# A two-layer fused block on one core: counts by transpose, the first normalised rows on ScalarE, and new instruction orders on all five queues

## The chip, the cores and the metric

The kernel runs on one core of one Trainium2 chip. The metric is device time in microseconds. Three runs of the kernel before gave 139.61, 140.84 and 141.25 us, median 140.84.

## What is computed

The input x is 2 x 1024 tokens of 128 values. With LN(v) = (v - mean) / sqrt(var + 1e-5):

```
n       = LN(x)
normed  = n * rsqrt(max(sum(n*n), 1e-12))
count   = sum over the sequence of relu(normed @ normed^T)     (one number per token)
c       = softplus(count * W1 + b1)                          (128 values per token)
x       = x + LN(concat(n, c) @ W2)
m       = LN(x)
h       = silu(m @ w1 * s1) * (m @ w2 * s2)                  (512 values)
h       = gelu(h @ h1 * hs1);  h = gelu(h @ h2 * hs2)        (512 values)
x       = x + LN(h @ w3 * s3)
```

The input has the shape (2, 1024, 128), so the similarity runs inside each sequence of 1024 tokens. All products are to be good to float32.

## The kernel before

**Tiling.** The 2048 tokens are four groups g = 0 to 3 of 512 (GW), each four tiles of 128 (GT). Two groups make a batch b of 1024 tokens (BG = 2). Tokens lie on partitions for the layer norms and on the free dimension for the FFN, so each group is transposed twice on TensorE: n_transpose(g) for the similarity, a_transpose(g) for the FFN. Float32 accuracy is kept by splitting a value into a float16 high part and a float16 low part: n_hi and n_lo, sp_hi and sp_lo, a_hi and a_lo, and for the hidden layers he/ho_hi and he/ho_lo. High parts are made by ScalarE, low parts by VectorE.

**Stages.** (1) ln0(g) on VectorE, root(g) on ScalarE, inverse_root(g) on VectorE, then the normalised rows, n_rows(g): groups 0 and 1 on VectorE (L979), groups 2 and 3 on GpSimd (L351). (2) similarity(b, i): for each of 8 row tiles of a batch, six products of 512 columns fill two PSUM banks; relu_sums on ScalarE (L406) reads them and accumulates a sum per token in `rows`. Tile n + 2 waits until n has been read. (3) counter(g) on TensorE (L673) spreads the four count columns of a group over 128 partitions; z_size, z_positive, softplus_exp and softplus_ln on ScalarE and softplus_sum, softplus_hi and softplus_low on VectorE make the softplus. (4) attn_data(g) and attn_counter(g) are the two halves of the product with W2, with scale_data(g) on VectorE between them; attn_moments(g), residual(g), moments2(g) and norm2(g) follow, with GpSimd's rstd_pow(1, g) and rstd_pow(2, g) between (a power of -1/2 over 4 columns, L338), and for groups 2 and 3 shift(g) on GpSimd and norm2(g) on ScalarE. (5) a_high(g) and a_low(g); up(g, m) on TensorE, silu(g, m) on ScalarE, gate(g, m) on VectorE, up_hi and gate_low; hidden(layer, g, m) on TensorE, 8 products of 512 columns each, with gelu (two ScalarE passes) and hid_low on VectorE; down(g), ffn_out, ffn_moments, result.

**Weights.** They come as float32 in four loads (up_in, h1_in, h2_in, w3_in), all issued by SP at the start. ScalarE casts up and h1 (weights_high(0) to (2), weights_scaled(1) and (2), 1024 columns each), VectorE h2 and w3 (weights_high(3) to (5)). weights_low and weights_rest on VectorE serve a path for general weights: weights_rest finds whether any weight has low bits, flag_total and flag_out turn that into a flag, and TensorE reads the flag before the FFN. With these inputs the flag is zero and the low weights are not used.

**What sets the order.** Nothing is planned at run time. Each engine executes one list of calls written out by hand, in order, and semaphores tie the lists together. An instruction that waits holds up everything behind it in its own list. So a place in a list is a priority. ScalarE also holds one table of functions at a time; preload_act_table_set loads another.

TensorE runs keep_busy products on zeros at the start (16 and then 2).

## Time and profile before

| | before |
|---|---|
| runs, us | 139.61, 140.84, 141.25 |
| the profiled execution's own time, us | 139.06 |
| its span, first to last instruction, us | 137.3 |
| granted TensorE clock, mean | 0.969 |
| busy: TensorE, VectorE, ScalarE, GpSimd, us | 121.5, 119.4, 106.2, 23.8 |
| instructions | 2416 |

The span is what the profile covers; 1.76 us of the profiled execution lie around it. PE is TensorE, DVE VectorE, ACT ScalarE, POOL GpSimd, SPq the queue of SyncE. In a timeline a line gives start and length in microseconds, the engine, the line of the kernel, the operation and its tiles, and in brackets how long the engine had been idle and what ended that. Instructions on one engine overlap a little, so the distance from one start to the next says more than the length.

### The profile page before, as it was taken

The page shows a single profiled execution, that of the slowest core. Times are in us where ns is not written, and L with a number is a line of the kernel's source. Part 1 is how long each engine was busy: PE and PEld are TensorE (multiplying, and loading weights), DVE is VectorE, ACT ScalarE, POOL GpSimd, SP SyncE. Part 2 cuts the span into 40 slices and gives each one's busy share as a digit, 9 for nine tenths or more (in the row PEclk, how much of TensorE's full clock was granted, in tenths as well). Part 3 has the DMA queues.
Part 4 walks back from the last instruction along what each step waited for, and adds up shares of the span by engine and source line. Part 5 has one row for each costly group of instructions (what it writes and reads, how often), then busy time and mean ns, then how long its engine had stood idle before and what let it go on. Part 6 is the DMA issues. An engine that isn't in the chain of part 4 may idle for free.

```text
span 137.3 us, 2416 instructions
## 1 busy us (share of the span) xinstructions
PE 121.5 (89%) x756; PEld 64.6 (47%) x756; DVE 119.4 (87%) x386; ACT 106.2 (77%) x185; POOL 23.8 (17%) x40
## 2 busy tenths in 40 slices
PE   6978999999972999997998999999999999999800
PEld 2333375653461356442445446645644444778600
DVE  0979899998988999979997999999999984988880
ACT  3137899999999789998759769888797777857720
POOL 2010830004342300220070440000000340003000
PEclk9999999999998699999999999999999999999975
DMA  4899300000000000000000000000000000210102
GB/s 158 246 315 403 106 0 5 0 0 2 0 5 0 0 0 0 2 0 0 0 5 0 0 0 0 5 0 0 0 5 5 0 0 0 99 54 20 61 5 81
DMA packets 3757, 5.43 MB, mean 40 GB/s; under 512 B 416, under 2 KB 1824, under 8 KB 3744
## 3 DMA queue, kind: packets, MB, share of 16 engines
q1 hardware_dynamic: 3744, 5.25, 11.5%
q8 instruction: 8, 0.13, 0.4%
q14 instruction: 5, 0.04, 0.1%
HBM read 4.20 MB, written 1.05 MB: 38 GB/s over the span
## 4 chain that ended last, share of the span: by engine, by line
PE 45%; DVE 23%; ACT 16%; issue 5%; POOL 5%; DMA 2%; DVEq 0%; POOLq 0%
PE ps_two L730 14%; PE ps_two L733 14%; POOL rstd L338 5%; DVE stats L950 4%; PE ps_up L730 3%; ACT silu_f L479 3%; PE ps_up L733 3%; ACT relu_sink L413 2%; DVE x L1033 2%; DMA x<-data 2%; PE ps_up L661 2%; DVE mv L953 2%; DVE nrm L983 2%; ACT ho_hi L491 2%; DVE ho_lo L1080 1%
## 5 line engine op out<-in xcount | busy, mean ns | idle before, releaser
L338 POOL TENSOR_TENSOR rstd<-base,neg_half 128x4 f32<-128x4 f32 x11 | 16.2, 1477 | 88.0 <-DVE base L960 88.0
L730 PE MATMUL ps_two<-he_hi,w_hi 128*128 128x512 f16 (+1 forms) x80 | 25.4, 336 | 0.3
L733 PE MATMUL ps_two<-he_lo,w_his 128*128 128x512 f16 (+1 forms) x80 | 25.4, 337 | 0.0
L730 PE MATMUL ps_two<-ho_hi,w_hi 128*128 128x512 f16 x64 | 24.2, 379 | 0.8 <-DVE ho_lo L1080 0.8
L733 PE MATMUL ps_two<-ho_lo,w_his 128*128 128x512 f16 x64 | 24.3, 379 | 0.0
L506 ACT ACTIVATE gelu_f<-ps_two,colk 128x512 f32<-128x512 f32 (+1 forms) x36 | 22.8, 634 | 0.0
L413 ACT ACTIVATE relu_sink<-ps_up 128x1024 f32<-128x1024 f32 x16 | 16.3, 1022 | 1.4 <-PE ps_up L663 1.2
L502 ACT ACTIVATE ho_hi<-ps_two,colk 128x512 f16<-128x512 f32 (+1 forms) x20 | 12.0, 599 | 6.5 <-PE ps_two L733 6.3
L730 PE MATMUL ps_up<-a_hi,w_hi 128*128 128x512 f16 x32 | 13.1, 409 | 3.9 <-DVE a_lo L1057 3.5
L502 ACT ACTIVATE he_hi<-ps_two,colk 128x512 f16<-128x512 f32 x16 | 11.0, 684 | 4.7 <-PE ps_two L733 4.7
L1052 DVE CUSTOM_DVE_ANT_0 ho_lo<-gelu_f,ho_hi 128x512 f16<-128x512 f32 (+1 forms) x20 | 11.2, 581 | 2.8 <-ACT gelu_f L506 2.7
L733 PE MATMUL ps_up<-a_lo,w_hi 128*128 128x512 f16 x32 | 13.0, 405 | 0.0
L661 PE MATMUL ps_up<-n_hi 128*128 128x512 f16 x32 | 12.2, 381 | 0.8 <-DVE n_lo L990 0.6
L1074 DVE SCALAR_TENSOR_TENSOR gate_f<-ps_up,colk,silu_f 128x512 f32<-128x512 f32 x16 | 11.8, 750 | 0.5 <-ACT silu_f L479 0.2
L662 PE MATMUL ps_up<-n_lo,n_hi 128*128 128x512 f16 x32 | 12.1, 379 | 0.0
L663 PE MATMUL ps_up<-n_hi,n_lo 128*128 128x512 f16 x32 | 12.1, 379 | 0.0
L730 PEld LDWEIGHTS ps_two<-he_hi,w_hi 128*128 128x128 f16 x80 | 7.8, 97 | 7.5 <-issue 2.1
L730 PEld LDWEIGHTS ps_two<-ho_hi,w_hi 128*128 128x128 f16 x64 | 6.2, 97 | 10.1 <-issue 3.9
L1052 DVE CUSTOM_DVE_ANT_0 he_lo<-gelu_f,he_hi 128x512 f16<-128x512 f32 x16 | 10.5, 685 | 0.6 <-ACT gelu_f L506 0.6
L491 ACT ACTIVATE ho_hi<-gate_f 128x512 f16<-128x512 f32 x16 | 9.8, 629 | 1.3 <-PE ps_two L806 0.7
L1080 DVE SCALAR_TENSOR_TENSOR ho_lo<-ho_hi,gate_f 128x512 f16<-128x512 f16 x16 | 10.4, 685 | 0.1
L733 PEld LDWEIGHTS ps_two<-he_lo,w_his 128*128 128x128 f16 x80 | 7.8, 98 | 5.4
(129 smaller groups left out, 246.3 us busy)
## 6 DMA issues: line engine op xcount, KB each, us to landing
wf<-h_w SPq DMA_DIRECT2D x2, 1024.0 KB, 9.4
x<-data SPq DMA_DIRECT2D x4, 256.0 KB, 3.3
wf<-up_w SPq DMA_DIRECT2D x1, 512.0 KB, 5.3
out<-x SPq DMA_DIRECT2D x2, 256.0 KB, 2.0
out<-x SPq DMA_DIRECT2D x4, 128.0 KB, 1.7
wf<-w_w SPq DMA_DIRECT2D x1, 256.0 KB, 10.7
aw<-attn_w SPq DMA_DIRECT2D x1, 128.0 KB, 3.9
ident<-identity SPq DMA_DIRECT2D x1, 64.0 KB, 3.1
```

Of the source, the lines that this page charges most:

```text
L338: nc.gpsimd.tensor_tensor(rstd[:, n - 1, g], base[:, n - 1, g], neg_half[:, 0:GT], ALU.pow).then_inc(rstd_ready[n], 1)
L413: nc.scalar.activation(relu_sink[:, n % 2], pair, ACT.Relu, accum_out=rows[:, b, i:i + 1]).then_inc(relu_done, 1)
L491: nc.scalar.activation(ho_hi[:, g % BG, m], gate_tile(n), ACT.Copy, scale=1.0 / LO_SCALE).then_inc(up_hi_ready, 1)
L502: nc.scalar.activation(dst[:, g % BG, m, half_cols(h)], src, ACT.Gelu, scale=scale[:, m:m + 1]).then_inc(hid_hi_ready, 1)
L506: nc.scalar.activation(gelu_f[:, n % 4, half_cols(h)], src, ACT.Gelu, scale=scale[:, m:m + 1]).then_inc(gelu_done, 1)
L661: nc.tensor.matmul(dst, n_hi[:, r], n_hi[:, c], start=True, stop=False)
L662: nc.tensor.matmul(dst, n_hi[:, r], n_lo[:, c], start=False, stop=False)
L663: mm = nc.tensor.matmul(dst, n_lo[:, r], n_hi[:, c], start=False, stop=True)
L730: nc.tensor.matmul(dst, w_hi[:, w], hi, start=first, stop=False)
L733: return nc.tensor.matmul(dst, w_for_lo, lo, start=False, stop=last)
L1052: return nc.vector.tensor_tensor_reduce(dst, src, hi, LO_SCALE, 0.0, ALU.subtract, ALU.max, sink[:, n:n + 1])
L1074: nc.vector.scalar_tensor_tensor(out=gate_tile(n), in0=up_bank(m, 1), scalar=by, in1=silu_f[:, n % 4], op0=ALU.mult, op1=ALU.mult).then_in ...
```

## The change

- **Counts.** counter(g) calls `transpose` with the broadcast count column as input and the identity, where it called `matmul` of the same operands in float32.
- **First group's rows.** n_rows(0) moves from VectorE to ScalarE, as x * pow0 + shift0, with shift0 = -mean * pow0 made by one new VectorE instruction in inverse_root(0). n_transpose(0) waits for ScalarE's rows; n_rows_vec now counts group 1 alone.
- **Orders.** The lists of ScalarE, TensorE, VectorE and GpSimd are rearranged. One more table load is added on ScalarE, since softplus(3) moves behind silu(1). One more keep_busy product follows the first half of the first similarity tile. SP's list is unchanged.

```diff
+            def n_rows(g):                                   # in ScalarE's block
+                act.wait_ge(shift0_ready, 1)
+                for t in range(GT):
+                    ins = nc.scalar.activation(nrm[:, g, t], x[:, g, t], ACT.Identity, bias=shift0[:, t:t + 1],
+                                               scale=pow0[:, g, t:t + 1])
+                ins.then_inc(n_rows_act, 1)
...
-                if g < BG:
-                    pe.wait_ge(n_rows_vec, g + 1)
+                if g == 0:
+                    pe.wait_ge(n_rows_act, 1)
+                elif g < BG:
+                    pe.wait_ge(n_rows_vec, g)
...
-                    mm = nc.tensor.matmul(ps_row[:, i, t * P:(t + 1) * P],
-                                          rows[:, b, j:j + 1].to_broadcast([P, P]), ident[:], start=True, stop=True)
+                    mm = nc.tensor.transpose(ps_row[:, i, t * P:(t + 1) * P],
+                                             rows[:, b, j:j + 1].to_broadcast([P, P]), ident[:])
...
                 nc.vector.reciprocal(pow0[:, g], root0[:, g]).then_inc(pow0_ready, 1)
+                if g == 0:
+                    dve.wait_ge(pow0_ready, 1)
+                    nc.vector.scalar_tensor_tensor(out=shift0[:], in0=mv[:, 0, 0, :, 0], scalar=-1.0,
+                                                   in1=pow0[:, 0, 0:GT], op0=ALU.mult,
+                                                   op1=ALU.mult).then_inc(shift0_ready, 1)
```

The lists after the change, up to the places that the prediction names (calls in order, arguments shortened; R(b,i) is relu_sums, S(b,i) similarity, T[..] a table load):

```
GpSimd:  n_rows 2, n_rows 3, row_length 0, 1, 2, 3, pow(1,0), pow(2,0), pow(1,1), pow(2,1), pow(1,2), pow(1,3),
         pow(2,2), shift 2, pow(2,3), shift 3, pow(3,0), ...
ScalarE: T[sqrt], root 0, n_rows 0, root 1, n_high 0, n_high 1, weights_high 0, R(0,0), weights_high 1, root 2, R(0,1),
         root 3, R(0,2), weights_high 2, R(0,3), R(0,4), n_high 2, z_size 0, R(0,5), attn_weights_high, n_high 3,
         T[exp/log], exp 0, R(0,6), R(0,7), z_positive 0, ln 0, R(1,0), z_size 1, R(1,1), exp 1, z_positive 1, ln 1,
         R(1,2), R(1,3), weights_scaled 1, R(1,4), z_size 2, exp 2, R(1,5), z_positive 2, R(1,6), ln 2, a_high 0,
         R(1,7), T[silu], silu(0,0), silu(0,1), weights_scaled 2, a_high 1, silu(0,2), silu(0,3), up_hi(0,0),
         up_hi(0,1), silu(1,0), up_hi(0,2), silu(1,1), up_hi(0,3), z_size 3, silu(1,2), silu(1,3), T[exp/log], exp 3,
         z_positive 3, ln 3, T[gelu], gelu(0,0,0), gelu(0,0,1), up_hi(1,0..2), gelu(0,0,2), up_hi(1,3), gelu(0,0,3),
         gelu(0,1,0..3), norm2 2, gelu(1,0,0), gelu(1,0,1), a_high 2, gelu(1,0,2), gelu(1,0,3), ...
TensorE: keep_busy 16, n_transpose 0, keep_busy 2, n_transpose 1, S(0,0) first half, keep_busy 1, S(0,0) second half,
         S(0,1..4), n_transpose 2, counter 0, S(0,5), n_transpose 3, S(0,6), S(0,7), flag_total, attn_data 0,
         attn_data 1, S(1,0), counter 1, S(1,1), S(1,2), attn_counter 0, S(1,3), S(1,4), attn_counter 1, counter 2,
         S(1,5..7), a_transpose 0, [flag], attn_data 2, up(0,0), up(0,1), a_transpose 1, up(0,2), up(0,3), counter 3,
         up(1,0..3), hidden(0,0,0), attn_counter 2, attn_data 3, hidden(0,0,1), attn_counter 3, hidden(0,0,2..3),
         hidden(0,1,0..3), hidden(1,0,0), hidden(1,0,1), a_transpose 2, hidden(1,0,2..3), hidden(1,1,0), up(2,0),
         up(2,1), hidden(1,1,1), down 0, a_transpose 3, ... (from here as before)
VectorE: ln0 0, inverse_root 0, ln0 1, inverse_root 1, n_rows 1, n_low 0, columns, n_low 1, ln0 2, ln0 3,
         weights_rest 1, inverse_root 2, inverse_root 3, weights_rest 2, 4, attn_weights, weights_rest 0, 3, 5, n_low 2,
         n_low 3, attn_weights_low, weights_high 3, flag_out, weights_low 0, scale_data 0, 1, softplus_sum 0, hi 0,
         low 0, weights_low 1, attn_moments 0, softplus_sum 1, hi 1, low 1, residual 0, moments2 0, attn_moments 1,
         norm2 0, residual 1, moments2 1, a_low 0, softplus_sum 2, norm2 1, hi 2, gate(0,0), gate(0,1), low 2, a_low 1,
         gate(0,2), gate(0,3), gate_low(0,0..1), gate(1,0..1), gate_low(0,2..3), scale_data 2, weights_low 2,
         gate(1,2..3), softplus_sum 3, hi 3, scale_data 3, low 3, attn_moments 2, hid_low(0,0,0..1), gate_low(1,0..3),
         hid_low(0,0,2..3), residual 2, attn_moments 3, moments2 2, weights_high 4, hid_low(0,1,0..3),
         weights_high 5, weights_low 3, 4, 5, hid_low(1,0,0), residual 3, a_low 2, moments2 3, hid_low(1,0,1..3),
         gate(2,0..1), hid_low(1,1,0), ffn_out 0, hid_low(1,1,1), ...
```

In the lists of before, weights_high(1) stood after R(1,6), weights_high(2) after silu(0,3), z_size(3), exp(3) and ln(3) ahead of the silu table, z_positive(3) after silu(0,1), columns after weights_rest(2), weights_high(4) after attn_moments(0), weights_high(5) after moments2(1), weights_low(1) after attn_moments(1), weights_low(3) after moments2(2), and attn_counter(3) and a_transpose(2) after hidden(1,0,0).

## Rows read from the trace of the kernel before

**Rows 1.** The page, busy tenths of each engine in 40 slices of 3.43 us.
```profile
PE   6978999999972999997998999999999999999800
...
DVE  0979899998988999979997999999999984988880
...
PEclk9999999999998699999999999999999999999975
```

**Rows 2.** Busy time by stretch, us: stretch, length, PE, PEld, DVE, ACT, POOL, clock.
```profile
12.00:44.00 32.00, 28.08 (x185) 15.75 (x183) 29.60 (x97) 31.19 (x57) 9.00 (x17) 0.99 0.10 34
```

**Rows 3.** Timeline at the start: start, length, engine, line, operation, tiles, idle before.
```profile
4.84 0.21 ACT L394 ACTIVATE root<-base 128x8 f32<-128x8 f32 x1 [2.84 <-DVE base L972]
...
9.78 0.39 PE L661 MATMUL ps_up<-n_hi 128*128 128x512 f16 x1 [0.20 <-DVE n_lo L990]
```

**Rows 4.** Timeline of ScalarE, 23 to 58 us.
```profile
23.97 1.28 ACT L530 ACT_TABLE_LOAD   x1
25.27 0.63 ACT L461 ACTIVATE z_abs<-z_abs 128x512 f32<-128x512 f32 x1
...
30.80 0.62 ACT L466 ACTIVATE z_abs<-z_abs 128x512 f32<-128x512 f32 x1
31.32 1.01 ACT L413 ACTIVATE relu_sink<-ps_up 128x1024 f32<-128x1024 f32 x1
...
32.31 0.78 ACT L455 ACTIVATE z_pos<-ps_row,col,colk 128x512 f32<-128x512 f32 x1
32.98 1.03 ACT L413 ACTIVATE relu_sink<-ps_up 128x1024 f32<-128x1024 f32 x1
...
34.99 1.05 ACT L432 ACTIVATE w_his<-wf 128x1024 f16<-128x1024 f32 x1
35.94 1.02 ACT L413 ACTIVATE relu_sink<-ps_up 128x1024 f32<-128x1024 f32 x1
...
44.94 0.69 ACT L479 ACTIVATE silu_f<-ps_up,colk 128x512 f32<-128x512 f32 x1
...
57.72 0.69 ACT L502 ACTIVATE he_hi<-ps_two,colk 128x512 f16<-128x512 f32 x1
```

**Rows 5.** Groups by line and shape: count, busy us, mean ns, idle before.
```profile
L684 PE MATMUL ps_row<-ident,rows 128*128 128x128 f32 x32 | 4.4, 279 | 0.0
...
L649 PE MATMUL ps_two<-ident,nrm 128*128 128x128 f32 x16 | 2.5, 278 | 0.7 <-DVE nrm L983 0.5
...
L439 ACT ACTIVATE nrm<-x,shift,rstd 128x128 f32<-128x128 f32 x8 | 3.3, 484 | 1.0 <-POOL shift L363 1.0
```

**Rows 6.** The load of h1 and h2: issue on SP's queue, then times to landing.
```profile
4.46 0.98 SPq L303 DMA_DIRECT2D wf<-h_w  x2
...
DMA to landing us min/median/max: 8.3/9.4/10.6
```

**Rows 7.** TensorE at the first gated product, and the stretch behind it.
```profile
43.75 0.59 PE L730 MATMUL ps_up<-a_hi,w_hi 128*128 128x512 f16 x1 [3.48 <-DVE a_lo L1057]
...
44.00:45.00 1.00, 1.00 (x4) 0.32 (x3) 0.97 (x9) 0.99 (x2) 0.17 (x1) 0.50 0.00 0
```

**Rows 8.** GpSimd's timeline: two of the eleven roots.
```profile
44.84 1.11 POOL L338 TENSOR_TENSOR rstd<-base,neg_half 128x4 f32<-128x4 f32 x1 [2.78 <-DVE base L960]
57.34 1.91 POOL L338 TENSOR_TENSOR rstd<-base,neg_half 128x4 f32<-128x4 f32 x1 [11.39 <-DVE base L960]
```

**Rows 9.** Timeline of TensorE, 59 to 80 us.
```profile
59.13 0.38 PE L730 MATMUL ps_two<-ho_hi,w_hi 128*128 128x512 f16 x1
...
63.22 0.38 PE L730 MATMUL ps_two<-ho_hi,w_hi 128*128 128x512 f16 x1 [0.48 <-DVE ho_lo L1080]
...
73.04 0.66 PE L724 MATMUL ps_row<-ident,nrm 128*128 128x128 f32 x4 [0.54 <-ACT nrm L439]
...
74.28 0.38 PE L730 MATMUL ps_two<-he_hi,w_hi 128*128 128x512 f16 x1
...
79.45 0.38 PE L730 MATMUL ps_up<-a_hi,w_hi 128*128 128x512 f16 x1
```

More of the change, by code:

```diff
@@ L557, in _ @@
             silu(0, [1])
-            z_positive(3)
+            weights_scaled(2)
             a_high(1)
             silu(0, [2])
+            silu(0, [3])
             up_hi(0, 0)
-            silu(0, [3])
-            weights_high(2)
+            up_hi(0, 1)
             silu(1, [0])
-            up_hi(0, 1)
             up_hi(0, 2)
             silu(1, [1])
-            weights_scaled(2)
             up_hi(0, 3)
+            z_size(3)
             silu(1, [2])
             silu(1, [3])
+            nc.scalar.preload_act_table_set("natural_log_exp_and_others")
+            softplus_exp(3)
+            z_positive(3)
+            softplus_ln(3)
             nc.scalar.preload_act_table_set("gelu_and_others")
             gelu(0, 0, [0])
+            gelu(0, 0, [1])
             up_hi(1, 0)
-            gelu(0, 0, [1])
             up_hi(1, 1)
@@ L583, in _ @@
             gelu(0, 1, [2])
+            gelu(0, 1, [3])
             norm2(2)
-            gelu(0, 1, [3])
-            a_high(2)
             gelu(1, 0, [0])
             gelu(1, 0, [1])
+            a_high(2)
             gelu(1, 0, [2])
+            gelu(1, 0, [3])
             silu(2, [0])
-            gelu(1, 0, [3])
             gelu(1, 1, [0])
+            silu(2, [1])
             norm2(3)
-            silu(2, [1])
             gelu(1, 1, [1])
+            silu(2, [2])
             a_high(3)
-            silu(2, [2])
             silu(2, [3])
@@ L607, in _ @@
             gelu(0, 2, [0])
+            silu(3, [2])
             up_hi(3, 0)
[L609 removed]
+            up_hi(3, 1)
             silu(3, [3])
[L611 removed]
+            gelu(0, 2, [1])
             up_hi(3, 2)
[L613 removed]
+            gelu(0, 2, [2])
             up_hi(3, 3)
[L615 removed]
             gelu(0, 2, [3])
@@ L822, in ffn @@
             def ffn(general):
+                attn_data(2)
                 up(0, general, [0])
@@ L836, in ffn @@
                 hidden(0, 0, general, [0])
+                attn_counter(2)
+                attn_data(3)
                 hidden(0, 0, general, [1])
+                attn_counter(3)
                 hidden(0, 0, general, [2])
@@ L923, in _ @@
             similarity(1, [4])
+            attn_counter(1)
+            counter(2)
             similarity(1, [5])
@@ L1256, in _ @@
             gate_low(0, 3)
-            attn_moments(2)
+            scale_data(2)
             weights_low(2)
-            residual(2)
             gate(1, 2)
             gate(1, 3)
+            softplus_sum(3)
+            softplus_hi(3)
+            scale_data(3)
+            softplus_low(3)
+            attn_moments(2)
+            hid_low(0, 0, [0])
+            hid_low(0, 0, [1])
             gate_low(1, 0)
```

174 lines of the change are left out of this document (80 added, 94 removed).

## The prediction, made before the changed kernel was run

> **What bounds the kernel now.** I read the page first, then the busy time by stretch, then the timelines of single engines, and last the waits for one another. On the page [rows 1] TensorE is busy nearly everywhere, but its digits hide three phases with different limits.
>
> From 12 to 44 us ScalarE is the limit: it is busy 31.19 of 32.00 us, TensorE 28.08, VectorE 29.60 [rows 2]. It evicts sixteen similarity tiles, spreads the softplus work between them and casts weights. What leaves this queue ahead of the first silu moves that silu, which starts at 44.94 [rows 4].
>
> From 44 to 74 us TensorE waits in small pieces for VectorE and GpSimd. Before its first gated product it is idle for 3.48 us; the granted clock is then 0.50, TensorE's lower level of 1.2 GHz [rows 7]. Later it waits 0.48 us for ho_lo and 0.54 us for norm2(2), whose root GpSimd makes [rows 9].
>
> From 74 us to about 120 us TensorE runs without a hole [rows 1, 9], with VectorE at 9 tenths and more until about 98 us beside it. An advance that reaches 79.45 [rows 9] is kept if VectorE has made up as much; nothing in the later edits creates or removes work there.
>
> **The change part by part.**
>
> *Start.* The first root ends at 5.05 [rows 3]. A reciprocal and one small VectorE instruction now follow at once (about 0.4 us, an estimate), then four rows on ScalarE: 8 of them took 3.3 us, so 1.65 us [rows 5], to about 7.1. ScalarE has nothing else then. The second group's rows gain from the place left on VectorE, but their root now stands behind ScalarE's rows. The first similarity product moves from 9.78 to some 9.5: take -0.3, between 0 (the second group sets it) and -0.4. The three keep_busy products fill waits: zero; if they don't, 3 x 0.22 us.
>
> *Counts.* A product over f32 takes two matmul records per call (32 for 16 calls), a transpose one (16 for 16) of the same mean, 279 and 278 ns [rows 5]. At the rate of the records that is about 0.5 us of TensorE per count. Three of four counts lie where ScalarE is the limit, the fourth in a wait: I take 0, and -0.5 as the other end.
>
> *ScalarE ahead of the first silu.* Slots, from one start to the next [rows 4]: weight cast 0.95, z 0.67, logarithm 0.52 (exp taken the same), similarity eviction 1.0, table 1.30. weights_high(2) comes in: +0.95. z_size(3), exp(3) and ln(3) leave: -1.71. weights_high(1) only changes place, but asks for h1 much earlier. The two loads land 8.3 and 10.6 us after their issues, the first issued at 4.46 [rows 6], so h1 is there at 12.8, where I put the end of the first eviction at 12.55: +0.25, and between 0 and 2.7 (if h1 lands with h2, near 15.5). VectorE asks for h1 at about 13.8 (weights_rest(1)). Of ScalarE's 0.81 us of idle [rows 2] I take 0.7 as filled by the early casts. Together -0.3 + 0.95 - 1.71 + 0.25 - 0.7 = -1.5: silu starts near 43.4.
>
> *TensorE at that point.* attn_data(2) now stands ahead of up(0), and a_high(0) ahead of the last eviction. By the same slots a_transpose(0) can run at 39.8, attn_data(2) until 40.9 and up(0) from 42.4, so the hole of 3.48 becomes about 1.5 us, so I expect the clock to stay at 2.4 GHz.
>
> *Silu block.* z_size(3), exp(3), z_positive(3) and ln(3) now lie in it with another table: 0.67 + 0.52 + 0.67 + 0.52 + 1.30 = 3.68. It sheds weights_high(2) and the old z_positive(3), 1.62. About 1.0 us of its waits for TensorE goes with the faster clock. Net +1.0. The first gelu moves from 57.72 [rows 4] to 57.72 - 1.5 + 1.0 = 57.2. The added switch is priced by the row: exp starts 1.30 us after the table's start [rows 4]. The Trainium skill ("ScalarE: Activation LUTs", What ACT_TABLE_LOAD costs) gives about 2.66 us per switch, of it some 1.38 a drain; by that the sum would be 1.4 us worse, and the trace does not agree.
>
> *The new queue behind ln(3).* softplus_sum(3) on VectorE waits for ln(3), near 55.9, and all of VectorE's queue waits with it. sum, high part, scaling and low part take 0.6, 0.35, 0.6 and 0.6 us (estimates: VectorE's instructions of that form over 512 columns are busy 0.69 and 0.42 us and overlap their successors by some 0.09), to 58.1; then TensorE's attn_counter(3), 12 products at 0.056, so 0.67, until 58.8. The first gelu pair is done by 57.2 + 1.15 = 58.35, a little before. attn_data(3), which waits for z_positive(3), is idle cover only: TensorE stands still about 1 us for it, between hidden(0,0,[0]) and [1]. So hidden(0,0,[2]) starts at 58.8, 0.3 earlier than 59.13 [rows 9], and attn_counter(3) is already done.
>
> *From there to up(2,0).* 20.32 us before [rows 9]. Its content is 80 products at 0.215 us (24 of them from 74.28 to 79.45), 17.2, four transposes 0.44 (0.11 apart) and attn_counter(3) 0.67: 18.3, so 2.0 us are waits. After: 17.2 + 0.44, and 0.75 us of waits that I leave (weights_high(4) just ahead of its need by hidden(1,0); norm2(2) holding up a gelu). 58.8 + 18.4 = 77.2, or -2.25. What removes the waits is order: gate_low(1) ahead of two hid_low, attn_counter(3) out of the middle, a_transpose(2) one hidden tile (1.72 us) later.
>
> *Roots.* A root took 1.91 us beside a 1024-wide weights_low and 1.11 us at 44.84 beside narrow casts [rows 8]. weights_low leaves its place behind moments; softplus work, stats or weights_high(4) come there. I expect 1.1 to 1.4; it is inside the waits above, not added. Bound: 0 to -0.8 for each of three.
>
> *VectorE.* It sheds four casts from the attention stage and takes weights_high(4), (5) and three weights_low in a row between hidden(0,1) and hidden(1,0)'s low parts. By my reading of its queue it is through moments2(3) and the same casts about as far ahead as TensorE; a lower bound is 1.2 us ahead, and then the gain ends at -1.2.
>
> **Sum.** -2.2 us: span 137.3 to 135.1, the profiled execution 139.06 to 136.9. That execution lies 1.78 us under the median of 140.84, and the three runs spread by 1.64. I put the difference on the median: 138.6. My hand chain has some fifty handovers, so the forecast's own range is 137.2 to 139.7.
>
> **Rivals.**
>
> *A. The extra table and ln(3) eat the gain (0.2).* VectorE has the whole queue of hid_low(0,0) and gate_low(1) behind softplus_sum(3). If the silu block does not start early, ln(3) comes at 58.5; sum to low, moments, two hid_low and four gate_low are 7.2 us on VectorE, and hidden(0,1,[0]) ends 0.9 later than before, while attn_counter(3), 0.67, and the stall at norm2(2), 0.7 from one record to the next, are then already paid or gone; the pile of casts behind gives the rest back at the wait for a_low(2). Left is about -0.1: 140.7. It decides from ln(3) later than some 58. For it: VectorE at 29.60 of 32 [rows 2]. Against: the clock hole goes.
>
> *B. TensorE still falls to 1.2 GHz (0.12).* Before, it did so in a hole of 3.48 us [rows 7]; two holes of 0.48 and 0.54 us kept the clock at full tenths [rows 1, 9]. Mine of 1.5 us lies between. Eight products at 0.43 in place of 0.215 us cost 1.7 on TensorE, about 1.0 on the path: 139.6. The Trainium skill ("TensorE: Matmul & The Clock Gate", Part 4: PE-mode transpose) says that a transpose does not count as busy for the clock; the counts and a_transpose(0) stand right there, so by it this rival gains weight. No row here separates transposes from the products beside them.
>
> *C. Slower: h1 is late (0.13).* Place: weights_high(1) on ScalarE, second in the similarity stage, with every eviction behind it, and weights_rest(1) on VectorE ahead of two reciprocals. Nothing needed h1 so early before. Each microsecond of landing beyond 12.8 is one on ScalarE's path; beyond about 15 the kernel is slower. At h2's 15.5 it is -2.2 + 2.7 = +0.5, 141.3; with the clock lost as well, 142.3. For it: the rate of the loads changes between runs. Against: h1 was issued first [rows 6].
>
> *D. The roots don't shorten (0.1).* weights_high(4) is a cast from SBUF and softplus_sum(1) reads two SBUF tensors, so the new neighbours may hold GpSimd up as well. Then up to three times 0.53 us comes back, half of it on the path: 139.4.
>
> **Numbers.** The forecast has 0.45; 1% of 140.84 is 1.4 us, about what a measurement of this kernel can tell from no change. Faster than 139.4: nearly all of the forecast, half of D, a third of B, little of A, and some of the spread of medians: 0.56. Slower than 142.3: a third of C and the tail of A, widened because C's price has no row: 0.12. Within: 0.32. The range takes in A and C's first figure, and below it a start and counts at their better ends: 136.6 to 141.5.
>
> **What would show it.** Right: silu_f starts near 43.4, clock 1.00 from 42 to 48, gelu near 57.2, TensorE's up(2,0) near 77.2, no root over 1.4. Wrong start: first similarity after 9.78. A: VectorE idle over 1 us ahead of the fourth softplus sum and up(2,0) at 79 or later. B: 0.50 near 42. C: ScalarE idle ahead of w_hi near 12.5. My whole chain is wrong if TensorE has new holes after 77, because VectorE then sets the pace to 98.

## The result and the profile after

| | before | after |
|---|---|---|
| median of the runs, us | 140.28 (139.61 to 141.25, 4 runs) | 136.25 (136.09 to 136.34, 4 runs) |
| ratio, 95% interval | | 0.9746 [0.9705, 0.9787] |
| the profiled execution: time, span, us | 139.06, 137.3 | 136.29, 134.5 |
| granted TensorE clock, mean | 0.969 | 0.984 |
| busy: TensorE, VectorE, ScalarE, GpSimd, us | 121.5, 119.4, 106.2, 23.8 | 119.1, 118.3, 107.8, 21.4 |

The kernel became 2.5% faster. Repeated with the first set of experiments, it took 136.56 us (135.89 to 136.79), ratio 0.9696 [0.9624, 0.9768]. Against the forecast of 138.6 (136.6 to 141.5) the direction is right and the time lies below the range. Between the two profiled executions the gain is 2.8 us.

The marks of the prediction, each from the timelines of the two profiled executions:

| start of | before | predicted | after |
|---|---|---|---|
| first similarity product | 9.78 | 9.5 | 9.70 |
| up(0) on TensorE | 43.75 | 42.4 | 41.71 |
| first silu | 44.94 | 43.4 | 42.78 |
| first gelu | 57.72 | 57.2 | 56.25 |
| hidden(0,0,[2]) | 59.13 | 58.8 | 58.09 |
| work after hidden(1,0,3) | 79.45 | 77.2 | 76.45 |
| end of the span | 137.3 | 135.1 | 134.5 |

The prediction calls the last place but one up(2,0). In the changed list hidden(1,1,0) stands ahead of up(2,0), and the 80 products that the sum counts end with hidden(1,0,3), so the table compares what follows that tile. up(2,0) itself starts at 78.18 in the changed kernel, 1.27 us earlier than before and 1.0 later than the mark as written.

The page, busy tenths in 40 slices, of the kernel after; it answers to [rows 1].

```profile
PE   6999899997996789799999999999999999999700
...
DVE  0889999989999999899999999899897999488780
ACT  3357999999999999998789779897688777747810
...
PEclk9999999999999999999999999999999999999985
```

The dip of the clock in the 13th and 14th slices is gone. Busy time by stretch of the kernel after, columns as in [rows 2]:

```profile
12.00:44.00 32.00, 28.76 (x187) 15.46 (x185) 30.85 (x101) 31.91 (x58) 9.76 (x22) 1.00 0.11 37
44.00:58.00 14.00, 11.68 (x80) 6.08 (x80) 13.43 (x24) 13.94 (x23) 0.00 (x0) 1.00 0.01 2
```

ScalarE is now busy 31.91 of 32.00 us and then 13.94 of 14.00, VectorE 30.85 and 13.43. These two engines have almost no slack left in these two stretches, while TensorE is busy 28.76 of 32.00 and 11.68 of 14.00 us, and that decides what the experiments find. ScalarE at the start and around the first silu and the first gelu, kernel after:

```profile
5.69 1.65 ACT L409 ACTIVATE nrm<-x,shift,pow 128x128 f32<-128x128 f32 x4 [0.47 <-DVE shift L996]
...
12.81 1.05 ACT L436 ACTIVATE w_hi<-wf 128x1024 f16<-128x1024 f32 x1
...
30.16 0.81 ACT L466 ACTIVATE z_pos<-ps_row,col,colk 128x512 f32<-128x512 f32 x1
...
42.78 1.27 ACT L490 ACTIVATE silu_f<-ps_up,colk 128x512 f32<-128x512 f32 x2
...
51.83 1.28 ACT L581 ACT_TABLE_LOAD   x1
53.12 0.63 ACT L472 ACTIVATE z_abs<-z_abs 128x512 f32<-128x512 f32 x1
...
56.25 0.69 ACT L513 ACTIVATE he_hi<-ps_two,colk 128x512 f16<-128x512 f32 x1
```

weights_high(1) starts at 12.81, right behind the first eviction and with no idle time noted: h1 was there. The added table takes 1.29 us to the start of exp, as the row of before said (1.30). VectorE and TensorE, kernel after:

```profile
40.77 0.68 DVE L1078 SCALAR_TENSOR_TENSOR a_lo<-ps_two,a_hi 128x512 f16<-128x512 f32 x1
...
54.97 0.69 DVE L1018 TENSOR_TENSOR sp<-z_abs,z_pos 128x512 f32<-128x512 f32 x1 [0.40 <-ACT z_abs L477]
```

```profile
41.71 0.38 PE L745 MATMUL ps_up<-a_hi,w_hi 128*128 128x512 f16 x1 [1.30 <-ACT relu_sink L424]
...
57.42 0.22 PE L708 MATMUL ps_row<-aw_hi,sp_hi 128*128 128x128 f16 x1 [0.30 <-DVE sp_lo L1028]
...
58.09 0.38 PE L745 MATMUL ps_two<-ho_hi,w_hi 128*128 128x512 f16 x1
...
76.45 0.38 PE L745 MATMUL ps_two<-he_hi,w_hi 128*128 128x512 f16 x1
...
78.18 0.38 PE L745 MATMUL ps_up<-a_hi,w_hi 128*128 128x512 f16 x1
```

a_lo comes 2.03 us earlier than before (42.80). It ends at 41.45 and the last eviction of the similarity stage at 41.47, so these two release up(0) (41.71) at the same time. VectorE waits 0.40 us for ln(3), and TensorE is at the place behind hidden(1,0,3) at 76.45, 3.00 us ahead of [rows 9]. GpSimd's eleven roots take 13.7 us in place of 16.2, a mean of 1247 ns in place of 1477; the longest is 1.40.

### The profile page after: what moved, and what is told of

Same layout as the page of the kernel before. It is cut to its first block, busy times and chain, and to the rows that moved or that the text cites. A ratio compares the mean times of both kernels' runs of the same rounds, so it can differ in the third digit from the quotient of the medians.

```text
span 134.5 us, 2389 instructions
## 1 busy us (share of the span) xinstructions
PE 119.1 (89%) x741; PEld 63.1 (47%) x741; DVE 118.3 (88%) x383; ACT 107.8 (80%) x190; POOL 21.4 (16%) x40
## 3 DMA queue, kind: packets, MB, share of 16 engines
HBM read 4.20 MB, written 1.05 MB: 39 GB/s over the span
## 4 chain that ended last, share of the span: by engine, by line
PE 47%; ACT 34%; DVE 9%; issue 7%; POOL 0%; DVEq 0%; ACTq 0%; POOLq 0%
PE ps_two L745 15%; PE ps_two L748 15%; ACT relu_sink L424 9%; PE ps_row L908 5%; ACT ho_hi L502 3%; ACT silu_f L490 3%; PE ps_up L745 3%; PE ps_up L748 3%; ACT gelu_f L517 2%; ACT z_abs L460 2%; DVE stats L966 2%; ACT z_pos L466 1%; ACT he_hi L513 1%; ACT z_abs L472 1%; PE ps_two L818 1%
## 5 line engine op out<-in xcount | busy, mean ns | idle before, releaser
L341 POOL TENSOR_TENSOR rstd<-base,neg_half 128x4 f32<-128x4 f32 x11 | 13.7, 1247 | 85.0 <-DVE base L976 85.0
L745 PE MATMUL ps_up<-a_hi,w_hi 128*128 128x512 f16 x32 | 12.1, 378 | 2.6 <-DVE gate_f L1095 1.3
L748 PE MATMUL ps_up<-a_lo,w_hi 128*128 128x512 f16 x32 | 12.1, 378 | 0.0
L966 DVE BATCH_NORM_STATS2 stats<-x 128x6 f32<-128x128 f32 x32 | 6.9, 280 | 3.4 <-DMA x<-data 3.4
```

The costliest lines, as they stand in the source:

```text
L341: nc.gpsimd.tensor_tensor(rstd[:, n - 1, g], base[:, n - 1, g], neg_half[:, 0:GT], ALU.pow).then_inc(rstd_ready[n], 1)
L745: nc.tensor.matmul(dst, w_hi[:, w], hi, start=first, stop=False)
L748: return nc.tensor.matmul(dst, w_for_lo, lo, start=False, stop=last)
```

## The experiments

My theory after the result: the order on ScalarE and VectorE carries the gain, each part worth what I had priced, with counts near nothing. The first rival: the clock (TensorE no longer falls to its lower level of 1.2 GHz) carries it. The second: the parts have no prices of their own and pay only together. Three groups of runs: one part taken out of the changed kernel, one part put into the kernel before, and several parts put into it. The last kernels of a group were chosen after the first had been seen. "Before" ran beside each.

### Parts taken out of the changed kernel

**e1_product.** The counts as the f32 product again.

```diff
-                    mm = nc.tensor.transpose(ps_row[:, i, t * P:(t + 1) * P],
-                                             rows[:, b, j:j + 1].to_broadcast([P, P]), ident[:])
+                    mm = nc.tensor.matmul(ps_row[:, i, t * P:(t + 1) * P],
+                                          rows[:, b, j:j + 1].to_broadcast([P, P]), ident[:], start=True, stop=True)
```

> The changed kernel with the counts spread by the float32 product again. Theory (the gain is ScalarE's shorter queue; counts are covered): 136.2 to 136.8 us, first silu within 0.3 us of 42.78. Rival (the counts carry the gain, 4 x 0.5 us of TensorE on the path): 138.2 us or more.

Measured: 137.18 us (136.81 to 137.43), 0.9741 [0.9673, 0.9808]; profiled span 135.5 against 134.6 for the changed kernel on the same chip. The first silu is at 43.73, 0.95 later, and the gelu at 57.23. Two waits of ScalarE for TensorE make it: z_size takes 1.19 us to the next start in place of 0.70, one eviction 1.39 in place of 1.00.

```profile
20.65 1.02 ACT L424 ACTIVATE relu_sink<-ps_up 128x1024 f32<-128x1024 f32 x1 [0.38 <-PE ps_up L678]
...
36.28 0.78 ACT L460 ACTIVATE z_abs<-ps_row,col,colk 128x512 f32<-128x512 f32 x1 [0.26 <-PE ps_row L699]
```

So the transposes are worth about 0.9 us here by the profiled executions and 0.6 by the medians (137.18 against 136.56). Both expectations missed: the theory ended at 136.8, the rival began at 138.2. I had priced the transposes at 0.

**e2_rows_vec.** Rows of group 0 on VectorE, ln0(1) ahead of inverse_root(0), as before.

```diff
             root(0)
-            n_rows(0)
             root(1)
...
             ln0(0)
-            inverse_root(0)
             ln0(1)
+            inverse_root(0)
+            n_rows(0)
             inverse_root(1)
```

> The changed kernel with the first group's rows on VectorE again (the small shift instruction gone, first reciprocal behind ln0(1)). Theory (the start gives 0.26 us once the landing of x is taken out): first similarity product 0.2 to 0.3 us later against the landing, time 136.3 to 136.7 us. Rival (ScalarE's queue absorbs it): 136.2 us, within 0.1 of the changed kernel.

Measured: 136.64 us (136.33 to 136.84), 0.9773 [0.9669, 0.9876]. The first similarity product stands 6.60 us behind the landing of x, against 6.34 in the changed kernel: 0.26 us later. In the repetition of the changed kernel it stands 6.15 behind. The first eviction is steadier: 8.44 us behind the landing in both profiles of the changed kernel, 8.65 here and 8.66 before, so the start gives 0.2 us. By the two medians of the changed kernel the time is 0.1 to 0.4 us longer. The start is where I had put it.

**e3_early_softplus.** softplus(3) ahead of the first silu again, counter(3) ahead of the flag, one table load less.

```diff
             relu_sums(1, [7])
+            z_size(3)
+            softplus_exp(3)
+            softplus_ln(3)
             nc.scalar.preload_act_table_set("silu_and_others")
...
+            z_positive(3)
             weights_scaled(2)
...
-            z_size(3)
             silu(1, [2])
             silu(1, [3])
-            nc.scalar.preload_act_table_set("natural_log_exp_and_others")
-            softplus_exp(3)
-            z_positive(3)
-            softplus_ln(3)
# TensorE
-                counter(3)
...
             a_transpose(0)
+            counter(3)
```

> The changed kernel with softplus(3) ahead of the silu table again (z_size, exp, ln before the table, z_positive after silu(0,1), the count before the flag), so one table load less. Theory (what left the queue ahead of the first silu is the gain): first silu at 45.0 to 45.5, TensorE idle for 3 us or more ahead of up(0) and the clock down to 0.50 there; the block behind is shorter by 3.0, so of the 2.6 us only 0 to 1.0 come through: 136.2 to 137.3 us. Rival 1 (the late softplus is what bought the whole gain, by the clock): 138.5 us or more. Rival 2 (the added table of 1.30 us is a plain loss): 134.9 to 135.8 us.

Measured: 139.53 us (139.27 to 139.92), 0.9963 [0.9923, 1.0003]: 3.0 us slower than the changed kernel, nearly the time before. Busy time by stretch, first TensorE and third VectorE, last but two the clock:

```profile
42.00:44.00 2.00, 1.46 (x18) 1.01 (x17) 1.51 (x6) 1.60 (x3) 0.03 (x1) 1.00 0.00 0
44.00:46.00 2.00, 1.84 (x11) 0.93 (x9) 0.00 (x0) 1.97 (x3) 0.00 (x0) 1.00 0.00 0
```

The clock is 1.00 throughout, so the first rival, which has the time right (138.5 or more), has the reason wrong: in this order late softplus does not pay by the clock. The silu starts at 45.75; VectorE, with its new order, has nothing to do from 44 to 46. A part of the loss is the place I gave counter(3), which makes TensorE wait 1.87 us for the last eviction; how large a part, no kernel separates. My expectation missed by 2 us.

**e4_low_behind and e5_low_behind_one.** weights_low(1), (2) and (3) back behind attn_moments(1), attn_moments(2) and moments2(2), beside GpSimd's roots; in e5 each is a reduction over one operand of the same width.

```diff
             softplus_low(0)
-            weights_low(1)
             attn_moments(0)
...
             attn_moments(1)
+            weights_low(1)
             norm2(0)
...
             attn_moments(2)
+            weights_low(2)
...
             moments2(2)
+            weights_low(3)
             weights_high(4)
# e5 only, in weights_low(i):
+                if i in (1, 2, 3):
+                    nc.vector.tensor_reduce(sink[:, ...], wf[:, c:c + w], AX.X, ALU.max).then_inc(w_lo_ready, 1)
+                    return
```

> The changed kernel with weights_low(1) and (2) back behind attn_moments(1) and (2) and weights_low(3) back behind moments2(2), beside GpSimd's roots. Theory: VectorE's 1024-wide work on two SBUF operands holds the root up (1.9 us in place of 1.0 to 1.4 for three roots), and in the new order norm2 and the a parts behind it stand on the path: up(0) at 42.3 to 42.6 in place of 41.7, time 137.2 to 138.2. Rival: the roots take 1.9 us but the waits behind them have room in the new order, as with the other parts that were priced at nothing: 136.1 to 136.8.

> The same order as the kernel with the three weights_low behind the moments, but each of the three is a reduction over one SBUF operand of the same width; the low weights of these parts are left out, so part of the output's general path isn't computed. Theory (the operand, not the place): roots of 1.0 to 1.4 us and 136.0 to 136.9. Rival (the place in VectorE's queue, that is 1.1 us of work ahead of the softplus sums): roots of 1.0 to 1.4 us, but the same 137.2 to 138.2 as its twin.

Measured: e4 138.88 us (138.62 to 140.00), 0.9927 [0.9883, 0.9970]; e5 138.86 us (137.88 to 139.11), 0.9874 [0.9790, 0.9958]. One root and TensorE's largest wait, in e4:

```profile
59.51 1.91 POOL L341 TENSOR_TENSOR rstd<-base,neg_half 128x4 f32<-128x4 f32 x1 [16.60 <-DVE base L976]
```

```profile
71.51 0.39 PE L745 MATMUL ps_two<-he_hi,w_hi 128*128 128x512 f16 x1 [1.40 <-DVE w_his L1153]
```

and the same two in e5:

```profile
59.54 1.01 POOL L341 TENSOR_TENSOR rstd<-base,neg_half 128x4 f32<-128x4 f32 x1 [16.59 <-DVE base L976]
```

```profile
71.51 0.39 PE L745 MATMUL ps_two<-he_hi,w_hi 128*128 128x512 f16 x1 [1.39 <-DVE w_his L1153]
```

The operand decides how long a root takes (1.91 against 1.01 us beside instructions of 1.22 and 1.21 us), and in this order it decides nothing else: both kernels lose 2.3 us against 136.56, more than any expectation had (138.2), and both have up(0) at 42.7. What costs is the place. In front of norm2(0) the 1.2 us delay a_lo and up(0) by 0.9; the three together push weights_high(5) back, and hidden(1,0) waits 1.40 us for its w_his. So keeping weights_low away from the roots pays here by the place in VectorE's list, not by shorter roots.

**e6_cast_late.** weights_high(2) back behind silu(0,3).

```diff
-            weights_high(2)
...
             silu(0, [3])
+            weights_high(2)
```

> The changed kernel with weights_high(2) behind silu(0,3), where it stood before. Theory (ScalarE is full on both sides of the first silu): the silu starts 0.5 to 0.95 earlier if VectorE's a_lo lets it, else not; the gelu starts no earlier than 56.2, and the time is 136.0 to 136.7. Rival (VectorE's a_lo sets up(0), so that the cast in front was free and behind it costs its 0.95): gelu at 57.0 to 57.2 and 136.9 to 137.4.

Measured: 137.16 us (137.13 to 137.21), 0.9840 [0.9791, 0.9890]. The rival's numbers hold, its reason does not: the silu follows right behind its table (41.43 to 42.72) and does not wait for a_lo. In the similarity stage the cast was free because it lay in ScalarE's waits for TensorE; without it the next two evictions wait:

```profile
16.56 1.02 ACT L424 ACTIVATE relu_sink<-ps_up 128x1024 f32<-128x1024 f32 x1 [0.46 <-PE ps_up L678]
17.86 1.02 ACT L424 ACTIVATE relu_sink<-ps_up 128x1024 f32<-128x1024 f32 x1 [0.18 <-PE ps_up L678]
...
57.03 0.69 ACT L513 ACTIVATE he_hi<-ps_two,colk 128x512 f16<-128x512 f32 x1
```

The first silu stays (42.72), and the gelu comes 0.78 later. The same 0.95 us of ScalarE are worth nothing in one stage and 0.8 in the next.

### Parts put into the kernel before

**b1_transpose.** Only the counts as transposes (the diff of e1 reversed).

> The kernel before with the counts spread by the transpose, and nothing else. Theory (counts are covered by ScalarE): 0 to -0.5 us against the kernel before, first silu within 0.5 us of 44.94. Rival (counts carry the gain): -1.5 us or more.

Measured: 139.92 us (138.07 to 140.75, and one run of 318.78 left out), 0.9974 [0.9922, 1.0026]: nothing. The slots of ScalarE ahead of the first silu are those of before within 0.11 us. The profiled execution, at 140.22 us one of the longer ones, has the clock at 0.50 from 44 to 48 us, where before had 0.64, and 13.26 us from the first silu to the first gelu, where before had 12.78; one execution doesn't tell whether the transposes have a part in that.

**b2_fill.** Twelve products on zeros in the hole before up(0).

```diff
             counter(3)
+            pe.wait_ge(relu_done, B * NR - 1)
+            for _ in range(12):
+                nc.tensor.matmul(ps_up[:, 0], warm[:, 0:P], warm[:], start=True, stop=True)
```

> The kernel before with twelve products on zeros, 12 x 0.216 us, in TensorE's hole of 3.48 us ahead of the first up(0), and nothing else. If the fall of the clock to 1.2 GHz is a cause: clock 1.00 from 42 to 48, second silu 1.0 to 1.6 us earlier than 46.50, and the time 0.8 to 1.5 us under the kernel before, with less scatter. If the clock is only a sign of the hole: within 0.3 us of the kernel before.

Measured: 139.78 us, 0.9994 [0.9937, 1.0051]. Busy time by stretch and TensorE's next wait:

```profile
44.00:48.00 4.00, 2.44 (x12) 1.13 (x12) 3.96 (x17) 3.16 (x4) 1.11 (x1) 1.00 0.00 0
```

```profile
47.44 0.66 PE L724 MATMUL ps_two<-ident,nrm 128*128 128x128 f32 x4 [1.52 <-DVE nrm L1049]
```

The clock holds 2.4 GHz where it was 0.50 in [rows 7], and a_transpose(1) waits 1.52 us for VectorE's norm2(1) instead. From the first silu to the first gelu it is 12.77 us against 12.78: the dip in the profiled execution of before had cost nothing. What a longer one costs, b2 does not show. So holding the clock alone isn't the gain, and rival B's price of 1.0 us is wrong for the dip that it was worked out from. Whether the changed kernel would lose by a fall was not run. There norm2(1) is ready at 43.1 and a_transpose(1) follows up(0) at once (43.43), so VectorE would not hide it.

**b3_one_operand.** The three weights_low beside roots as one-operand reductions (the edit of e5 in the order of before; their low weights are not computed).

> The kernel before with weights_low(1), (2) and (3), those beside GpSimd's roots, replaced by a reduction over the same 1024 columns with one operand from SBUF (the low weights of these three parts are left out; they are not used with these inputs). Same order, same length of about 1.2 us. If a second operand from SBUF holds GpSimd up: the roots at 39.69, 57.34 and 68.64 take 1.0 to 1.1 in place of 1.91 us and the time falls by 0.3 to 1.5 us. If mere business of VectorE does: roots stay at 1.9 and the time stays within 0.3 us.

Measured: 137.95 us (137.28 to 138.77), 0.9893 [0.9768, 1.0018]. The interval touches 1. In the profiled executions the roots at 39.93, 56.67 and 67.21 take 1.01 us, and the gelu is at 57.05 in place of 57.72, a_transpose(2) at 71.25 in place of 73.04. In the old order residual(1) and residual(2) stand right behind their roots in VectorE's list and wait 0.90 us each; here they don't wait. There a short root seems to be worth 1 to 2 us for the three; e4 and e5 show that this isn't so in the new one.

**b8_h2_casts_late.** weights_high(4) and (5) out of VectorE's attention stage.

```diff
             attn_moments(0)
-            weights_high(4)
...
             moments2(1)
-            weights_high(5)
...
             hid_low(0, 0, [3])
+            weights_high(4)
...
             hid_low(0, 1, [3])
+            weights_high(5)
```

> The kernel before with weights_high(4) and (5) on VectorE moved from the attention stage to places behind hid_low(0,0,3) and hid_low(0,1,3), and nothing else. Theory (VectorE's list is what the silu waits for once ScalarE's is short, but ScalarE's is not short here): a_lo, at 43.09 to 43.75 before, and up(0) 0.5 to 0.9 earlier, the first silu within 0.1 of 44.94, time -0.5 to 0. Rival (VectorE alone sets the silu): silu 0.5 earlier or more and 1 us or more off the time.

Measured: 140.19 us (139.35 to 141.16), 1.0024 [0.9986, 1.0063]; up(0) still at 43.75, silu at 45.24. Nothing, as the time of the theory had it, but its first half fails: a_lo isn't earlier. weights_high(5) stood behind a_lo, and the time freed by weights_high(4) becomes a longer wait of residual(0) for GpSimd's root (0.31 before):

```profile
32.87 1.13 DVE L1033 SCALAR_TENSOR_TENSOR x<-ps_two,rstd,x 128x128 f32<-128x128 f32 x4 [1.13 <-POOL rstd L338]
```

**b4_late_softplus.** softplus(3) behind silu(1) with its table load, attn_data(2) ahead of up(0), counter(3) behind up(0,3), attn_counter(2) and attn_data(3) behind hidden(0,0,0), on VectorE scale_data(3) behind hid_low(0,0,0). ScalarE's part:

```diff
-            z_size(3)
...
-            softplus_exp(3)
...
-            softplus_ln(3)
             nc.scalar.preload_act_table_set("silu_and_others")
...
-            z_positive(3)
...
+            z_size(3)
             silu(1, [2])
             silu(1, [3])
+            nc.scalar.preload_act_table_set("natural_log_exp_and_others")
+            softplus_exp(3)
+            z_positive(3)
+            softplus_ln(3)
             nc.scalar.preload_act_table_set("gelu_and_others")
```

> The kernel before with only this of the change: z_size(3), exp(3), z_positive(3) and ln(3) behind silu(1), with the added table load, counter(3) behind up(0,3), attn_data(2) ahead of up(0), attn_counter(2) and attn_data(3) behind hidden(0,0,0). Theory (late softplus is worth 3 us in the new order, and most of it is its own): the first silu at 43.2 to 43.6 in place of 44.94, up(0) at 42 to 42.4, time 1 to 2 us under the kernel before, 138.0 to 139.2. Rival (it pays only with the roots and the other orders): silu earlier by the same, but given back at ln(3) and norm2(2) before 77 us, time within 0.6 of the kernel before.

Measured: 143.42 us (143.08 to 143.96), 1.0228 [1.0149, 1.0306]: 3 us slower, outside both expectations. ScalarE, TensorE and VectorE:

```profile
42.15 1.28 ACT L552 ACT_TABLE_LOAD   x1
44.58 0.69 ACT L479 ACTIVATE silu_f<-ps_up,colk 128x512 f32<-128x512 f32 x1 [1.15 <-PE ps_up L734]
...
61.74 0.69 ACT L502 ACTIVATE he_hi<-ps_two,colk 128x512 f16<-128x512 f32 x1
```

```profile
43.95 0.38 PE L731 MATMUL ps_up<-a_hi,w_hi 128*128 128x512 f16 x1 [1.36 <-DVE a_lo L1058]
```

```profile
58.45 0.89 DVE L951 BATCH_NORM_STATS2 stats<-ps_row 128x6 f32<-128x128 f32 x4 [2.26 <-PE ps_row L697]
```

The kernel before had:

```profile
43.65 1.28 ACT L555 ACT_TABLE_LOAD   x1
```

```profile
42.80 0.69 DVE L1057 SCALAR_TENSOR_TENSOR a_lo<-ps_two,a_hi 128x512 f16<-128x512 f32 x1
```

The table is in 1.5 us earlier than that, and the silu then waits 1.15 us: up(0) stands behind a_lo, which VectorE reaches at 43.01 (42.80 before). Two chains end together at the first silu of the kernel before, ScalarE's list and VectorE's to a_lo. Shortening the first gives 0.36 us, and the silu block then carries softplus(3) and a table, and 1.1 us more of ScalarE's waits (2.40 against 1.30). The clock is low in it as well (0.58 from 44 to 48), and no run puts b2's products into this kernel, so what part of the loss is the clock's is not shown.

### Several parts put into the kernel before

| kernel | it is | median, us | ratio | up(0) | silu | gelu |
|---|---|---|---|---|---|---|
| b4_late_softplus | late softplus(3) | 143.42 | 1.0228 | 43.95 | 44.58 | 61.74 |
| b5_late_one | b4 + one-operand reductions of b3 | 142.72 | 1.0266 [1.0160, 1.0373] | 43.26 | 44.31 | 61.04 |
| b6_late_one_casts | b5 + weights_high(1), (2) early | 143.22 | 1.0277 [1.0226, 1.0329] | 44.33 | 45.38 | 62.10 |
| b7_late_one_casts_tr | b6 + counts as transposes | 143.09 | 1.0263 [1.0208, 1.0317] | 44.38 | 45.43 | 62.05 |
| b9_both_tails | b7 without the reductions, VectorE's new order, new orders from the first silu on | 141.72 | 1.0141 [1.0060, 1.0221] | 45.87 | 46.92 | 61.52 |
| the changed kernel | | 136.25 | 0.9746 | 41.71 | 42.78 | 56.25 |

```diff
# b6, ScalarE                        # b9, VectorE from flag_out on as in the changed kernel; ScalarE from the
             relu_sums(0, [0])       # silu table on, TensorE from the flag on, GpSimd's pow(1,3) ahead of
+            weights_high(1)         # pow(2,2): as in the changed kernel
...
+            weights_high(2)
             relu_sums(0, [3])
...
             relu_sums(1, [6])
-            weights_high(1)
...
             silu(0, [3])
-            weights_high(2)
```

> The kernel before with late softplus(3) (as in b4_late_softplus, 143.42 us) and with weights_low(1) to (3) as one-operand reductions (as in b3_one_operand, 137.95 us; the low weights of these parts are left out). Theory (two chains meet at the first silu, and each alone hides the other): up(0) at 43.0 to 43.2 in place of 43.95 and the first silu at 43.7 to 43.9 in place of 44.58, but the silu block still carries 3 us more; time 141 to 142. Rival (the two add up independently): 143.4 - 2.0 = 141.4 with silu no earlier than 44.5, the gain coming from the later roots.

> b5_late_one with weights_high(1) and (2) in the first half of the similarity stage, as in the changed kernel; the low weights of three parts are left out. Theory (what late softplus puts into the silu block has to be shed there again): the silu block shortens by 0.95 and the clock hole stays, 139.8 to 141. Rival (ScalarE's slack is elsewhere; weights_high(2) only comes ahead of silu instead): first silu 0.9 later than in b5_late_one and the same time within 0.4.

> b6_late_one_casts with the counts as transposes. Theory (with ScalarE's slack gone, the counts of the similarity stage now stand on the path, as in the changed kernel where they are worth 0.9 us): 0.5 to 1.0 us under b6_late_one_casts. Rival (they pay only in the changed kernel's order of counts and evictions): within 0.3 of it.

> The kernel before with transposes, both h1 casts early, late softplus(3), and from the first silu on the changed kernel's orders on ScalarE and TensorE, with the changed kernel's order on VectorE from weights_high(3) on. The start (rows of group 0 on VectorE) and the order of evictions and products inside the similarity stage stay as before. Theory (VectorE's order is what lets late softplus pay): a_lo and up(0) at 42 to 43, first silu at 43.0 to 44.0, gelu 13.4 to 13.9 behind it, time 136.8 to 138.6. Rival (the order inside the similarity stage is what counts): silu no earlier than 44.8 and 139.5 or more.

b5 moves up(0) by 0.69 and the silu by 0.27: the two chains meet, as expected, but the rest goes with the clock, since up(0) starts at half the clock and takes 1.05 us to the silu in place of 0.63, and the time misses both expectations. b6 follows its rival, if not within its 0.4 us: the time is 0.5 longer, the silu comes 1.07 later and the silu block is as long as in b5 (16.72 against 16.73 us to the gelu), because waits for gate_f and z_pos, not ScalarE, fill it there. b7 is within 0.3 of b6, again the rival. b9 has everything except the start and the order of evictions and products inside the similarity stage, and is still 5.5 us over the changed kernel, as its rival had it (139.5 or more). VectorE in b9:

```profile
35.55 0.69 DVE L998 TENSOR_TENSOR sp<-z_abs,z_pos 128x512 f32<-128x512 f32 x1 [1.73 <-ACT z_pos L455]
...
44.92 0.69 DVE L1058 SCALAR_TENSOR_TENSOR a_lo<-ps_two,a_hi 128x512 f16<-128x512 f32 x1
```

and ScalarE in b9:

```profile
33.66 1.02 ACT L413 ACTIVATE relu_sink<-ps_up 128x1024 f32<-128x1024 f32 x1 [1.03 <-PE ps_up L664]
34.58 0.19 ACT L413 ACTIVATION_READ_ACCUMULATOR relu_sink<-ps_up 128x1 f32 x1
34.67 0.77 ACT L455 ACTIVATE z_pos<-ps_row,col,colk 128x512 f32<-128x512 f32 x1
```

z_positive(1) runs at 34.67 where the changed kernel has it at 30.16, because in the old list it stands behind R(1,3), and the new VectorE list has softplus_sum(1) ahead of residual(0). From there a_lo is 4.15 us late (44.92 against 40.77), and the silu 4.14; the silu block, again with a low clock (0.71 from 44 to 48), takes another 1.1. So the lists are one plan. That late softplus gains 3 us in one order and costs 3 in another is shown by e3 and b4, and that VectorE's new order does not pay with the old similarity stage by b9. That it is z_positive's place that does it is read from the waits: no kernel moves it alone, and which of the moves inside the similarity stage is the least that suffices was not tried.

### Could it be faster still

**c2_pool_cast2** puts weights_scaled(1) and (2) on GpSimd (ahead of its first root); **c3_gpsimd_highs** puts weights_scaled(2) and all of up_hi(0) and up_hi(1) there, z_positive(3) ahead of its table and attn_counter(3) behind hidden(0,0,2).

```diff
# GpSimd
+                nc.gpsimd.tensor_scalar(w_his[:, ...], wf[:, ...], W_SCALE / LO_SCALE, 0.0, ALU.mult, ALU.add)
+                nc.gpsimd.tensor_scalar(ho_hi[:, g % BG, m], gate_tile(n), 1.0 / LO_SCALE, 0.0, ALU.mult, ALU.add)  # c3
```

> The changed kernel with weights_scaled(1) and (2) cast by GpSimd in its idle stretch from 21 to 32 us, off ScalarE's full queue. Theory (ScalarE's queue from 12 to 61 us is the path): 0.94 us less ahead of the first silu and 0.94 less behind it, each GpSimd cast 3.5 us; time 134.5 to 135.6 us. Rival (VectorE is as full, and its two-operand work now waits for GpSimd or slows it): 136.2 us or more, with longer VectorE instructions from 21 to 30 us.

> The changed kernel with up_hi(0), up_hi(1) and weights_scaled(2) on GpSimd in place of ScalarE, z_positive(3) ahead of the exp/log table, attn_counter(3) behind hidden(0,0,2). Theory (the silu block, 13.94 of 14 us busy on ScalarE, is the limit): eight casts of 0.4 us and one of 0.95 leave ScalarE, the first gelu moves from 56.25 to 54.5 to 55.5, and 135.2 to 136.0 in all. Rival (GpSimd's casts of 512 columns take 0.6 to 1.1 us and hold VectorE's gate_low up, or TensorE's hidden(0,0) waits for the slower high parts): gelu no earlier than 56 or hidden(0,0) with new waits, 136.2 to 137.5.

Measured: c2 136.25 us (135.88 to 136.68), 0.9748 [0.9637, 0.9858]; c3 136.36 us (136.21 to 136.60), 0.9720 [0.9650, 0.9789]. Neither beats the changed kernel (136.25 and 136.56). In c2 the silu stays at 42.78, right behind its table (41.48): the 0.94 us that left ScalarE's list come back as waits of its evictions for TensorE, which take 1.08 us more. In c3 ScalarE has gaps, and TensorE waits for VectorE instead:

```profile
49.85 0.38 PE L757 MATMUL ps_up<-a_hi,w_hi 128*128 128x512 f16 x1 [1.05 <-DVE gate_f L1107]
```

## Why the prediction was wrong

Two steps failed: laying the distance of one profiled execution to a median of three runs on the forecast, and the step "ScalarE ahead of the first silu" with "Counts" at 0. The forecast missed the median by 138.6 - 136.25 = 2.35 us: 1.74 from the first, 0.61 from the second.

**The profiled execution put on the median (1.7 us).** My sum gave 136.9 for the profiled execution; it is 136.29. I then added the 1.78 us by which the profiled execution of before lay under its median. The changed kernel's own lies 0.04 over its median. Sixty-two later runs of before (186.74 and 698.86 left out) spread from 138.70 to 141.50, median 140.0, and only five are under 139.06: the profile of before had caught one of the quickest, which is 1.0 of the 1.78 us, and the three runs lay high, which is 0.8. The changed kernel spreads over 0.9 us in eight runs, median 136.3. So what varied in the kernel before is mostly absent in the changed one, and I carried its size over as a constant. Between these medians the gain is 3.7 us, where my sum had 2.2. A part of the scatter goes with the clock: the 14 runs of before under 139.5 show a mean granted clock of 0.968 to 0.973, and the 18 from 139.8 to 140.4 show 0.958 to 0.970, most of them 0.962 to 0.964. The 15 above 141 show either 0.955 to 0.957 or 0.968 to 0.970, and b2_fill holds the clock in its profile and still spreads over 1.95 us, so the rest stays open.

**The step "ScalarE ahead of the first silu" (0.6 us).** The silu came at 42.78 for 43.4. Slots on ScalarE from the first eviction to the first silu sum to 33.10 us before and 30.98 after, 2.12 less where I had 1.2 less. Terms as forecast and as measured: the cast in, +0.95 and +0.94; z, exp and ln of group 3 out, -1.71 and -1.90; idle for TensorE filled, -0.7 and -0.90; h1, +0.25 and 0. Not in my sum: roots 2 and 3 at 0.19 in place of 0.56 us, -0.37, and n_high +0.15. Putting one cast back elsewhere (e6) brings back 0.85 us of waits at the evictions, so the casts do fill them. Putting the products back (e1) brings 0.43 back there and 0.45 at z_size: the step "Counts" took 0, with -0.5 as its end, and in the new order it is -0.9. These two don't add to the 0.90 of filled waits; either edit undone brings most of it back. I had reasoned that counts lie where ScalarE is the limit. They did (b1: nothing), but once ScalarE's waits are gone, two of TensorE's longer counts show as waits of ScalarE, 0.4 to 0.5 us each.

**Right, and why.** The start gave 0.08 us, or 0.2 to 0.26 against the landing of x, for 0.3. The table costs 1.29 us, and h1 came in time (rival C falls). The silu block is 13.47 us against 12.78, +0.69 for +1.0. Its term "about 1.0 us of its waits for TensorE goes with the faster clock" was -1.49 (silus 0.94, a_high 0.55), but not by the clock as far as shown: b2 holds the clock and keeps the block at 12.77. From hidden(0,0,[2]) to the end of hidden(1,0,3) it is 18.36 us for the 18.4 predicted. The advance then is nearly kept to the end: 3.00 at 76.45 and 2.8 in the span. By the rule of the Trainium skill ("ScalarE: Activation LUTs", What ACT_TABLE_LOAD costs) a switch would be 2.66 us; the load in the changed kernel, with ScalarE busy up to it, is followed by exp 1.29 us after its start.

**Rivals.** A: ln(3) starts at 54.32 and VectorE waits 0.40 us, not 1. B: the clock is 1.00 from 42 to 48, behind a wait of 1.30 us. The Trainium skill's rule on transposes ("TensorE: Matmul & The Clock Gate", Part 4: PE-mode transpose) gave this rival weight, and in the changed kernel, where transposes stand there, the clock did not fall. In b4, with counts as products, the clock still fell. Two stretches of b4, columns as in [rows 2]:

```profile
40.00:44.00 4.00, 0.88 (x13) 0.77 (x14) 3.06 (x8) 3.41 (x5) 2.18 (x3) 1.00 0.02 4
44.00:48.00 4.00, 3.55 (x11) 1.45 (x12) 3.96 (x17) 1.38 (x2) 1.11 (x1) 0.58 0.00 0
```

TensorE was busy 0.88 of 4 us, and the granted clock is 0.58 behind it. D: the roots shorten, to 1.01 to 1.40 us. That I took nothing extra for them is right in the new order (e5 against e4). The weakest sentence was that VectorE, by my reading of its queue, is "about as far ahead as TensorE". It held (moments2(3) starts 2.2 us earlier than before), but e4 and e5 lose 2.3 us by three places in VectorE's list, and b9 loses 5.5 where that list doesn't match ScalarE's.

## What to carry to other kernels

Where two or three engines end together, an edit has no price of its own: here it gave nothing alone (transposes, VectorE's casts), cost 3 us alone (late softplus), and took 0.1 to 3 us away when it was taken out of the finished order, so trace each list to the same meeting point before adding up one of them. Price a move of 1 us of work by what stands behind it in the new list, not by what it disturbed in the old. And don't lay the distance of one profiled execution to a scattered median on the forecast: say how far the runs spread, and put the range over both.

## What was not expected of the hardware

- A root on GpSimd takes 1.91 us beside a 1.22 us instruction of VectorE with two SBUF operands and 1.01 beside one of 1.21 us with one (e4, e5), over the same 1024 columns. The third such root takes 2.29 in e4 and 1.01 in e5.
- A cast of 1024 columns on GpSimd takes 1.1 us (c2), hardly more than ScalarE's slot of 0.95, where I had expected 3.5; 512 columns take 0.62 to 0.83 (c3). GpSimd, c2:

```profile
21.17 2.19 POOL L374 TENSOR_SCALAR w_his<-wf 128x1024 f16<-128x1024 f32 x2
```

- Half the clock for about 3 us of TensorE cost nothing in the profiled execution of before (b2), since VectorE's norm2(1) set the pace there.
